# A new engine order in a state-space mixer, and its variance squares moved off GpSimd

## The edit

The squares for the variance leave GpSimd: ScalarE squares the group's output in one pass, VectorE adds the upper half of the columns to the lower half in one add, and TensorE sums the two halves that are left by accumulating two products per half of the tokens instead of one. GpSimd's three passes are gone. The order of the steps is changed on all engines, in the steady loop and in the drain; the order of the loads on SyncE and the steps before the first group are changed too (left out here).

```diff
@@ -642,21 +641,6 @@
                 pool.tensor_tensor(heads(state[:, 1, :]), heads(state[:, 0, :]), per_head(of_group(kept.tot, g)), ALU.mult).then_inc(s2_decayed, 1)
 
             @of_groups
-            def square(g):
-                pool.wait_ge(y_done, XT * (g + 1))
-                after(pool, var_mm, g)
-                flat = y[:, g % 2].rearrange("p j t -> p (j t)")
-                pool.tensor_tensor(sq[:], flat, flat, ALU.mult).then_inc(sq_done, 1)
-
-            @of_groups
-            def sum_squares(g):
-                half_w = XT * OWN // 2
-                pool.wait_ge(sq_done, g + 1)
-                pool.tensor_tensor(sq[:, 0:half_w], sq[:, 0:half_w], sq[:, half_w:], ALU.add).then_inc(sq_pair, 1)
-                pool.wait_ge(sq_pair, g + 1)
-                pool.tensor_tensor(sq[:, 0:OWN], sq[:, 0:OWN], sq[:, OWN:2 * OWN], ALU.add).then_inc(sq_sum, 1)
-
-            @of_groups
             def inverse_root(g):
                 pool.wait_ge(ve_done, g + 1)
                 after(pool, add_done, OT * g)
@@ -677,31 +661,25 @@
             code_adds(0, 5)
             for i in range(GROUPS - 1):
                 at = QFIRST + QSTEPS * i
-                square(i - 1)
                 code_adds(at, at + 1)
-                sum_squares(i - 1)
                 code_adds(at + 1, at + 2)
+                code_adds(at + 3, at + 7)
+                code_adds(at + 2, at + 3)
                 decay_c(i, 0)
-                code_adds(at + 2, at + 3)
                 inverse_root(i - 1)
                 decay_c(i, 1)
-                code_adds(at + 3, at + 7)
                 decay_state(i)
                 code_adds(at + 7, at + 13)
             for i in range(GROUPS - 1, LAST):
                 at = QFIRST + QSTEPS * i
-                square(i - 1)
                 code_adds(at, at + 1)
-                sum_squares(i - 1)
                 code_adds(at + 1, at + 2)
                 decay_c(i, 0)
                 code_adds(at + 2, at + 5)
+                inverse_root(i - 1)
                 decay_c(i, 1)
-                code_adds(at + 5, at + 8)
-                inverse_root(i - 1)
-                code_adds(at + 8, at + 9)
+                code_adds(at + 9, at + 13)
                 decay_state(i)
-                code_adds(at + 9, at + 13)
 
         @block.vector
         def _(dve):
@@ -805,6 +783,11 @@
                                              in1=p_y[j // 2][:, j % 2 * OWN:(j % 2 + 1) * OWN], op0=ALU.mult, op1=ALU.add).then_inc(y_done, 1)
 
             @of_groups
+            def sum_squares(g):
+                dve.wait_ge(sq_done, g + 1)
+                dve.tensor_tensor(sq[:, 0:2 * OWN], sq[:, 0:2 * OWN], sq[:, 2 * OWN:], ALU.add).then_inc(sq_sum, 1)
+
+            @of_groups
             def variance(g):
                 dve.wait_ge(var_mm, g + 1)
                 after(dve, rs_done, g)
@@ -844,117 +827,105 @@
...
             for i in range(GROUPS - 1):
                 at = QFIRST + QSTEPS * i
+                sum_squares(i - 1)
+                weigh_x(i, 0)
                 code_adds(at, at + 1)
-                weigh_x(i, 0)
                 code_adds(at + 1, at + 2)
+                code_adds(at + 2, at + 3)
+                variance(i - 1)
+                code_adds(at + 3, at + 4)
+                code_adds(at + 4, at + 5)
+                tap(i + 1, 0, 1)
+                tap(i + 1, 0, 2)
+                weigh_x(i, 1)
+                tap(i + 1, 0, 3)
                 gated(i - 1)
-                variance(i - 1)
-                code_adds(at + 2, at + 3)
-                tap(i + 1, 0, 1)
-                weigh_x(i, 1)
-                tap(i + 1, 0, 2)
-                code_adds(at + 3, at + 4)
...
             for i in range(GROUPS - 1, LAST):
                 at = QFIRST + QSTEPS * i
                 scan(i + 1, 0)
                 tap(i + 1, 1, 2)
                 code_adds(at, at + 2)
+                sum_squares(i - 1)
+                code_adds(at + 2, at + 3)
                 weigh_x(i, 0)
+                code_adds(at + 3, at + 4)
+                weigh_x(i, 1)
+                code_adds(at + 4, at + 5)
+                code_adds(at + 5, at + 6)
+                variance(i - 1)
+                code_adds(at + 6, at + 7)
+                code_adds(at + 7, at + 9)
+                weigh_x(i, 2)
+                code_adds(at + 9, at + 10)
+                mix(i, 0)
                 gated(i - 1)
-                tap(i + 1, 2, 2)
-                variance(i - 1)
-                code_adds(at + 2, at + 3)
-                tap(i + 1, 1, 3)
-                tap(i + 1, 3, 2)
-                code_adds(at + 3, at + 4)
-                tap(i + 1, 3, 3)
-                code_adds(at + 4, at + 5)
-                weigh_x(i, 1)
-                code_adds(at + 5, at + 6)
-                weigh_x(i, 2)
-                code_adds(at + 6, at + 7)
-                tap(i + 1, 4, 2)
-                mix(i, 0)
-                code_adds(at + 7, at + 9)
-                tap(i + 1, 5, 3)
+                weigh_x(i, 3)
+                next_state(i)
                 add_out(i - 1, 0)
-                tap(i + 1, 0, 2)
-                tap(i + 1, 4, 3)
-                tap(i + 1, 0, 3)
-                next_state(i)
-                weigh_x(i, 3)
-                tap(i + 1, 4, 1)
-                tap(i + 1, 5, 1)
-                code_adds(at + 9, at + 10)
                 mix(i, 1)
                 skip(i)
-                tap(i + 1, 2, 1)
-                tap(i + 1, 5, 2)
-                code_adds(at + 10, at + 11)
                 add_out(i - 1, 1)
                 scan(i + 1, 1)
                 code_adds(at + 11, at + 12)
@@ -996,6 +967,12 @@
                 after(act, y_mm, OT * g - 1)
                 after(act, s2_decayed, g)
                 act.activation(state[:, 0, :], p_st[:], ACT.Copy).then_inc(s2_done, 1)
+
+            @of_groups
+            def square(g):
+                act.wait_ge(y_done, XT * (g + 1))
+                after(act, var_mm, g)
+                act.activation(sq[:], y[:, g % 2].rearrange("p j t -> p (j t)"), ACT.Square).then_inc(sq_done, 1)
 
             @of_groups
             def silu_gate(g, i):
@@ -1050,102 +1027,100 @@
...
             for i in range(GROUPS - 1):
                 at = QFIRST + QSTEPS * i
-                code_counts(at, at + 1)
                 evacuate(i, 5)
                 silu_conv(i, 0)
+                code_counts(at, at + 1)
+                code_counts(at + 1, at + 2)
                 code_left(at, at + 1)
-                code_counts(at + 1, at + 2)
                 code_counts(at + 2, at + 3)
-                silu_gate(i - 1, 0)
+                square(i - 1)
+                code_counts(at + 3, at + 4)
                 code_left(at + 1, at + 2)
                 code_left(at + 2, at + 3)
+                code_counts(at + 4, at + 5)
+                silu_gate(i - 1, 0)
...
             for i in range(GROUPS - 1, LAST):
                 at = QFIRST + QSTEPS * i
                 evacuate(i + 1, 0)
                 code_counts(at, at + 1)
-                silu_conv(i, 0)
-                evacuate(i, 5)
                 code_counts(at + 1, at + 2)
                 code_left(at, at + 2)
                 code_counts(at + 2, at + 3)
+                evacuate(i, 5)
+                silu_conv(i, 0)
+                code_counts(at + 3, at + 4)
                 code_left(at + 2, at + 3)
-                evacuate(i + 1, 1)
-                evacuate(i + 1, 3)
-                evacuate(i + 1, 2)
-                evacuate(i + 1, 4)
+                square(i - 1)
+                code_counts(at + 4, at + 5)
+                code_counts(at + 5, at + 6)
+                code_left(at + 3, at + 4)
+                code_counts(at + 6, at + 7)
+                code_left(at + 4, at + 5)
+                silu_gate(i - 1, 0)
                 silu_conv(i, 1)
-                code_counts(at + 3, at + 4)
-                code_left(at + 3, at + 4)
-                silu_gate(i - 1, 0)
-                code_counts(at + 4, at + 5)
-                silu_gate(i - 1, 1)
-                code_left(at + 4, at + 5)
-                code_counts(at + 5, at + 6)
-                copy_bt(i, 0)
-                copy_bt(i, 1)
                 code_left(at + 5, at + 6)
-                code_counts(at + 6, at + 7)
                 code_left(at + 6, at + 7)
                 code_counts(at + 7, at + 8)
+                code_counts(at + 8, at + 9)
                 code_left(at + 7, at + 8)
-                copy_bt(i, 2)
-                copy_state(i)
-                code_counts(at + 8, at + 9)
+                code_counts(at + 9, at + 10)
                 code_left(at + 8, at + 9)
-                code_counts(at + 9, at + 10)
+                copy_bt(i, 0)
                 code_left(at + 9, at + 10)
                 code_counts(at + 10, at + 11)
+                code_counts(at + 11, at + 12)
+                silu_gate(i - 1, 1)
+                code_counts(at + 12, at + 13)
```

(185 more changed lines are left out.)

29 lines of the change are left out of this document (12 added, 17 removed).

## What the kernel has to compute

```python
xBC = jax.nn.silu(conv)                      # conv: 4 taps along the tokens
state = state * dA_t + dtx_t * B_t           # per step, per head
y_t = jnp.einsum('bhpn,bhn->bhp', state, C_t)
y = ys + x * D
yg = y.reshape(B, L, G, GROUP_SIZE)
var = jnp.mean(yg * yg, axis=-1, keepdims=True)
yn = (yg * lax.rsqrt(var + EPS)).reshape(B, L, I) * norm_weight
yn = yn * jax.nn.silu(gate)
out = jnp.einsum('bli,di->bld', yn, out_proj_w)
```

```python
idx = jnp.searchsorted(bounds, normalized)
return (NF4_CODE[idx] * absmax).reshape(shape)
```

## Baseline

| what | before |
|---|---|
| time, median of 3 runs | 608.99 us (608.67 to 612.11) |
| the profiled execution | 610.73 us; span of its slowest core 608.9 us |
| spans of the 8 cores | 591.6 to 608.9 us |
| TensorE busy | 497.7 us (82%) |
| VectorE busy | 438.0 us (72%) |
| ScalarE busy | 359.3 us (59%) |
| GpSimd busy | 230.6 us (38%) |
| mean granted TensorE clock, slowest core | 0.911 |
| ScalarE activation of the codes, up to 128x1024 (L277) | 1020 ns, x112 |
| VectorE add of the codes, up to 128x1024 (L290) | 1384 ns, x48 |

### Profiler output for the unedited kernel

How to read it: one execution, slowest core, us unless ns; L and a number is a source line. 1 busy time by engine, 2 the same in 40 slices (tenths; PEclk the granted TensorE clock), 3 DMA queues, 4 the chain that set the end, 5 groups by cost and what they waited for, 6 DMA issues and landing times. The chain is left out here.

```text
span 608.9 us, 7012 instructions; the slowest of 8 cores (591.6 to 608.9 us)
## 1 busy us (share of the span) xinstructions
PE 497.7 (82%) x2320; PEld 327.3 (54%) x2320; DVE 438.0 (72%) x594; ACT 359.3 (59%) x481; POOL 230.6 (38%) x168
## 2 busy tenths in 40 slices
PE   4656897799979989969887979996963869984996
PEld 4333346346536745734643654473631768873894
DVE  4448889968987997698879877988621546566633
ACT  2428688477557587567755845895920437973211
POOL 2200546453453345164550454175240141775100
PEclk9859899999989899899998988997976979996898
DMA  6907599669859958955993796394595697600000
GB/s 181 333 8 191 152 185 235 195 128 211 276 138 201 277 172 158 284 180 147 225 276 95 181 319 209 104 232 148 131 265 173 176 298 223 210 2 0 2 1 34
DMA packets 37779, 105.91 MB, mean 174 GB/s; under 512 B 5600, under 2 KB 11360, under 8 KB 36336
## 3 DMA queue, kind: packets, MB, share of 16 engines
q1 hardware_dynamic: 28672, 66.11, 36.7%
q0 software_dynamic: 6912, 24.19, 21.0%
q10 hardware_dynamic: 2160, 15.17, 6.7%
HBM read 72.56 MB, written 8.72 MB: 133 GB/s over the span
## 5 line engine op out<-in xcount | busy, mean ns | idle before, releaser
L1155 PE MATMUL m_p_in<-m_xn,m_w 128*128 128x512 f32 (+2 forms) x640 | 238.1, 525 | 31.1 <-DVE m_cv L719 27.0
L1155 PEld LDWEIGHTS m_p_in<-m_xn,m_w 128*128 128x128 f32 x640 | 127.0, 205 | 119.9 <-issue 110.0
L277 ACT ACTIVATE q_left<-q_count 128x1024 f32<-128x1024 int8 (+2 forms) x112 | 112.7, 1020 | 24.7 <-DMA q_acc<-q_left 22.8
L719 DVE SCALAR_TENSOR_TENSOR m_cv<-m_p_in,m_cp,m_cv 128x511 f32<-128x511 f32 (+2 forms) x144 | 97.1, 694 | 29.0 <-ACT m_cv L976 28.1
L270 ACT ACTIVATE q_count<-q_w 128x1024 int8<-128x1024 f32 (+2 forms) x112 | 112.4, 1011 | 1.6 <-DMA m_dn<-in_dn 1.6
L296 POOL DMA_DIRECT2D q_acc<-q_left x48 | 43.6, 915 | 118.3 <-ACT q_left L277 49.9
L976 ACT ACTIVATE m_cv<-m_p_in,m_cp 128x512 f32<-128x512 f32 (+1 forms) x48 | 35.4, 736 | 66.5 <-PE m_p_in L1155 66.5
L1155 PE MATMUL m_p_ou<-m_ow,m_y 128*128 128x512 f32 x128 | 64.4, 650 | 9.9 <-DVE k_sacc L830 9.6
L636 POOL TENSOR_TENSOR m_exc<-m_exc,m_cv 128x1024 f32<-128x1024 f32 x16 | 41.4, 2608 | 76.1 <-ACT m_cv L984 76.1
L290 DVE TENSOR_TENSOR q_acc<-q_acc,q_left 128x1024 f32<-128x1024 f32 (+2 forms) x48 | 66.4, 1384 | 0.0
L1155 PEld LDWEIGHTS m_p_ou<-m_ow,m_y 128*128 128x128 f32 x128 | 26.6, 211 | 41.1 <-issue 40.7
(11 more groups left out here) (185 smaller groups left out, 710.9 us busy)
## 6 DMA issues: line engine op xcount, KB each, us to landing
m_w<-in_w SPq DMA_DIRECT2D x40, 512.0 KB, 11.3
q_acc<-q_left POOLq DMA_DIRECT2D x30, 512.0 KB, 7.8
m_ow<-in_ow SPq DMA_DIRECT2D x16, 512.0 KB, 11.9
m_dab<-dat SPq DMA_DIRECT2D x16, 512.0 KB, 11.3
m_exc<-exc SPq DMA_DIRECT2D x16, 512.0 KB, 8.6
q_acc<-q_left POOLq DMA_DIRECT2D x12, 448.0 KB, 4.7
q_w<-in_w ACTq DMA_DIRECT2D x5, 1024.0 KB, 10.8
dq_rows<-q_acc ACTq DMA_DIRECT2D x5, 1024.0 KB, 3.9
```

Source lines behind the costliest of these rows:

```text
L277: act.activation(self.slot(self.left, m, self.ring), self.slot(self.count, m, self.counts), ACT.Relu, bias=self.both[self.pair(m)], scale= ...
L719: dve.scalar_tensor_tensor(out=out, in0=bank("conv", g, j)[:, first + begin - d:first + width - d], scalar=kept.cp[:, g, j, TAPS - 1 - d:T ...
L1155: last = pe.matmul(out, stat(k), mov(k), start=(k == 0), stop=(k == KD - 1))
```

## Measured

The edit saved 5.3% of the run time.

| | before | after |
|---|---|---|
| time, median | 610.55 us (608.67 to 613.13) | 580.30 us (574.58 to 587.05) |
| ratio, with its 95% interval | | 0.947 (0.938 to 0.956) |
| the profiled execution | 610.73 us, span 608.9 us | 574.58 us, span 572.8 us |
| spans of the 8 cores | 591.6 to 608.9 us | 556.7 to 572.8 us |

What follows compares the result with a forecast made beforehand. TensorE and VectorE were taken as nearly full through the mixer, with instruction order deciding who waits. 609 us, less 9 (squares), 6 (taps) and 3 (end), plus 4 (TensorE) and 5 (new waits), gave 600 us, range 587 to 614.

Steps and rivals of the forecast that it cites:

- The end of the mixer: Mixer's end: the last group's codes end earlier, but variance, gating and both projections stand behind them; net gain about 3 us.
- TensorE's 9.62 us of idle time: Mixer's end, old kernel: TensorE idle because the output add stands on VectorE behind the codes' end, which waited 12.30 us.
- The strongest way to the other side: Codes' end not earlier, some 8 us added; VectorE's first add waits for squares: about 616 us; slower by over 1%: 0.23.
- Taps: Mixer: TensorE's 27.0 us wait for convolution taps on VectorE, shortened only in part by taps ahead of codes, about 6 us.
- The 9 us of waiting for GpSimd's sums: Mixer: TensorE's 9.2 us wait in two pieces for sums of squares on GpSimd goes away; 9 us less.
- The 4 us more on TensorE: Variance matmuls on TensorE double from 32 to 64 at 0.25 us: at most 8 us, pipelined an estimated 4 more.
- The 5 us of new waits behind a fuller VectorE: Mixer: new waits behind VectorE, which has little idle time and gains an add of 512 columns; 5 us more.

## Afterwards

### Why the prediction had the direction and missed the size

The main cause is the order of the steps, not the work that was moved: 26.5 of the 35.0 us that the profiled stretches lost lie in the start (10.5) and the drain (16.0). With the new order and the squares on GpSimd again, but in the last two passes placed behind accumulating DMAs of the codes, the kernel took 583.4 us beside 610.8 for the old one (ratio 0.955, from 0.938 to 0.971); the full change gave 0.947 (0.938 to 0.956), so what the move adds to the order is not clear of the noise. With the squares moved and the order left old it took 629.1 us beside 615.5. Forecast were 600 us, from 587 to 614; it became 580.3.

- *The start was not in the sum at all*, and is worth 10.5 us to the first output product. VectorE's first code add stood ahead of the first convolution tap and waited 11.18 us; TensorE waited 4.49 us for the masks of its sums and 6.14 us for the taps. The new order has the taps first, and a third projection ahead of the sums. With the new order of the start alone, on all engines, the first output product came 9.4 us earlier and the kernel took 606.4 us beside 615.5 (ratio 0.988, from 0.974 to 1.003). The forecast read only the group loop and the drain.
- *The end of the mixer, forecast at a net 3 us, gave 16.0*: this is the term that was mis-sized most. It was foreseen that the codes' end comes earlier, and that variance, gating and both projections, now behind it, give most of that back. The step that failed is the size of the first part: the only figure that the forecast had for it was TensorE's 9.62 us of idle time. In the means over the cores the codes' end comes 21.8 us earlier, 29.8 us behind the seventh group's squares instead of 51.6; it had waited 12.30 us for DMAs and no longer waits. What follows it up to the tail takes 16.3 us instead of 10.4, so 5.9 us were given back. The forecast priced gating and first projection behind that end, if it did not move, at some 8 us. The last group's own output is ready only 3.2 us ahead of the codes' end (419.26 and 422.50 us on the slowest core), so little waits for that end any more.
- *Part of both gains is TensorE's clock*, which the forecast left out. In the drain TensorE's own work took 35.1 us instead of 39.1, at a granted clock of 0.93 of full speed instead of 0.77; from the first projection to the first output product it took 49.6 us instead of 53.2, at 0.93 instead of 0.88 (means over the cores). Behind the 9.62 us of idle time the last eight products took 6.57 us at 0.56, near the half speed of 1.2 GHz; in the new kernel, behind 0.94 us of idle time, they took 3.67 us at the full 2.4 GHz. Not all of that cost is gone: the new kernel's first projection, 3.80 us idle before it, took 6.28 us.
- *The strongest way to the other side*, that the codes' end does not move and gating and the first projection come behind it (about 616 us), *was real*: it takes nothing more than leaving the squares on GpSimd. The new drain behind the old loop, with GpSimd squaring at its old place, took 628.8 us beside 615.5: GpSimd waits there 10.99 us for the last output with the codes' DMAs behind it, and the codes' end comes 50.4 us behind the seventh squares, hardly earlier than the 51.6 of the old kernel. The Trainium skill, "PSUM — Partial Sum Buffer", section "Engine vs sequencer instructions", calls the queues of ScalarE, VectorE and GpSimd strictly first in, first out. The trace agrees: in that kernel the last input of the codes' DMAs was ready at 446.04 us, the squares began at 452.94, and the next DMA was issued at 454.77. At the mixer's end the move's worth is that ScalarE's squares wait for the output (8.50 us) without holding anything that the codes need; with GpSimd's squares behind the DMAs the drain took 47.4 us, only 1.3 more.
- *Taps: 6 us of TensorE's wait were forecast to go, 15.7 went* (27.0 to 11.3 us). On the slowest cores, windows over the steady loop, before and after, show it as idle time (from and to, length, busy time of TensorE, of its weight loads, of VectorE, ScalarE and GpSimd, granted clock, DMA share and GB/s):

```profile
106.00:412.00 306.00, 274.24 (x1165) 162.34 (x1164) 258.76 (x309) 205.33 (x243) 135.03 (x85) 0.95 0.77 201
```

```profile
98.00:392.00 294.00, 274.82 (x1194) 162.94 (x1192) 266.49 (x320) 212.83 (x257) 91.69 (x66) 0.95 0.86 215
```

  On the slowest cores TensorE works 274 us in both at the same clock, and is idle for 31.8 us before (306.00 less 274.24) and 19.2 after. The order does much of this without the squares: the new steady loop alone, GpSimd squaring, brings the stretch from 301.1 to 294.5 us, at a granted clock of 0.90 instead of 0.94. But the squares moved in the old order cut the waits for taps too, on every core (20.4 to 27.0 us before, 10.5 to 16.1 then), so in the loop order and move are not cleanly parted. Which of the order's moves do it was not taken apart.
- *The 9 us of waiting for GpSimd's sums did go* from TensorE's waits. Only part of that is a gain of the move: with GpSimd squaring in the new order, behind the DMAs, 0 to 6.0 us of such waits were left on the cores, where the old kernel had 7.4 to 11.6.
- *The 4 us more on TensorE were right*: the variance products of a group take 0.95 us instead of 0.50, 3.6 us in 8 groups (2.6 as measured, since two of the old ones took 1.0 us). *The 5 us of new waits behind a fuller VectorE* did not come as waits for taps, and VectorE is hardly fuller (busy for 439.4 us instead of 438.0); the largest new waits are for loads, 6.5 us for the projections' weights and 3.8 us for the output weights.

### What to carry to other kernels

Read the start and the end of a software pipeline as carefully as its loop: nearly a third and nearly a half of this gain lay there, behind single instructions that wait at the head of an engine's queue. Ask of each instruction that waits long what stands behind it on the same engine, DMA issues included; an engine that is 38% busy can still hold up the kernel by its order. Two changes that each lose alone can win together: the squares moved alone gave 629.1 us and the new drain alone 628.8, beside 615.5; in the full change the drain is 16.0 us shorter.

### What the runs showed of the hardware that was not expected

VectorE's gating multiplies took 1.66 us for four in one group and 11.00 in the next, beside GpSimd's work. VectorE's lines of the kernel after, then GpSimd's:

```profile
107.50 1.66 DVE L803 SCALAR_TENSOR_TENSOR m_y<-m_y,m_dn,m_sg 128x256 f32<-128x256 f32 x4
154.34 11.00 DVE L803 SCALAR_TENSOR_TENSOR m_y<-m_y,m_dn,m_sg 128x256 f32<-128x256 f32 x4
```

```profile
154.59 4.00 POOL L262 TENSOR_TENSOR q_w<-q_w,q_inv 128x2048 f32<-128x2048 f32 x1
158.17 2.71 POOL L635 TENSOR_TENSOR m_exc<-m_exc,m_cv 128x1024 f32<-128x1024 f32 x1
160.48 1.07 POOL L647 TENSOR_TENSOR m_rs<-m_ve,m_half 128x2 f32<-128x2 f32 x1
161.17 2.69 POOL L635 TENSOR_TENSOR m_exc<-m_exc,m_cv 128x1024 f32<-128x1024 f32 x1
```

The longest of these multiplies took 9.8 us (9815 ns): begun at 154.34, it was over when GpSimd's run of four instructions was, at about 164 us. The others took 0.47 us each. The Trainium skill, "SBUF — State Buffer", section "Who interferes with whom", has it that a VectorE instruction with two inputs in SBUF contends with a GpSimd instruction that reads SBUF, and that issue order decides which of the two blocks. The trace agrees that the two contend, and shows a block that lasted over several GpSimd instructions in a row; it does not bear out the order, as the multiply that was held is recorded from 154.34 us and GpSimd's first instruction from 154.59. So although GpSimd is busy for 173.0 us instead of 230.6, the gating's mean rose from 709 to 1129 ns: in the new order more of GpSimd's work follows beside it in one run, and the gating lies beside it for 25.7 us in all instead of 9.4.
